# The middle stage of a two-block transformer layer: each tile's chain laid over three rounds of the loop where it had two

## What was changed

The loop has one more round. T_b and V of a tile come three rounds after its O, where they came two rounds after. Within a round TensorE's order was T_a(i-1), O(i), T_b(i-2), F(i-1), V(i-2), QP; it becomes T_b(i-3), O(i), T_a(i-1), V(i-3), QP, F(i-1). ScalarE's order was turn a, turn b, deviation a, deviation b, V's eviction, QP's evictions; it becomes turn b, turn a, deviation a, V's eviction, QP's evictions, deviation b. VectorE, GpSimd, the DMA issues, the buffers and the count of instructions are as before.

```diff
--- before.py
+++ after.py
@@ -645,11 +645,12 @@
                     t.wait_ge(sem["pcv"], 32)
                     t.wait_ge(sem["colv"], 1)
                 t.wait_ge(sem["wo"], 64 * (q + 1))
-                for i in range(NT + 2):
-                    if 1 <= i <= NT:
-                        t.wait_ge(sem["nma"], 48 * q + 16 + i)
-                        t.wait_ge(sem["tea"], 48 * q + 16 + i - 1)
-                        transposes(4, 0).then_inc(sem["tpa"], 1)
+                for i in range(NT + 3):
+                    if i >= 3:
+                        t.wait_ge(sem["nmb"], 16 * q + i - 2)
+                        if 16 * q + i - 3:
+                            t.wait_ge(sem["teb"], 16 * q + i - 3)
+                        transposes(5, 1).then_inc(sem["tpb"], 1)
                     if i < NT:
                         t.wait_ge(sem["xo"], 16 * q + i) if 16 * q + i else None
                         if n.at("qpm"):
@@ -658,11 +659,36 @@
                             for h in range(2):
                                 m = mm(bank(h), yq(i // 4, c, (i % 4) * 128, 128), mat(O_WO, c, h * 512, 512), c)
                         m.then_inc(sem["om"], 1)
-                    if i >= 2:
-                        t.wait_ge(sem["nmb"], 16 * q + i - 1)
-                        if 16 * q + i - 2:
-                            t.wait_ge(sem["teb"], 16 * q + i - 2)
-                        transposes(5, 1).then_inc(sem["tpb"], 1)
+                    if 1 <= i <= NT:
+                        t.wait_ge(sem["nma"], 48 * q + 16 + i)
+                        t.wait_ge(sem["tea"], 48 * q + 16 + i - 1)
+                        transposes(4, 0).then_inc(sem["tpa"], 1)
+                    if i >= 3:
+                        if i == 3:
+                            t.wait_ge(sem["wvp"], 16 * (q + 1))
+                        t.wait_ge(sem["teb"], 16 * q + i - 2)
+                        if 16 * q + i - 3:
+                            t.wait_ge(sem["ve"], 16 * q + i - 3)
+                        if n.at("qpm"):
+                            t.wait_ge(sem["qe"], n.at("qpm"))
+                        for c in range(8):
+                            for h in range(2):
+                                m = mm(bank(6 + h), xt(c, (i - 3) * 128, 128), mat(O_WVP, c, h * 512, 512), c)
+                        m.then_inc(sem["vm"], 1)
+                        if (i - 3) % 4 == 3:
+                            s = (i - 3) // 4
+                            if s == 0 and q:
+                                t.wait_ge(sem["wq"], 16)
+                            t.wait_ge(sem["xo"], 16 * q + min(i + 1, NT))
+                            for oc in range(8):
+                                k = n.up("qpm")
+                                if oc == 2:
+                                    t.wait_ge(sem["ve"], 16 * q + i - 2)
+                                if oc >= 4:
+                                    t.wait_ge(sem["qe"], k - 4)
+                                for c in range(8):
+                                    m = mm(bank((0, 1, 6, 7)[oc % 4]), mat(O_MQK, c, oc * 128, 128), xt(c, s * 512, 512), c)
+                                m.then_inc(sem["qpm"], 1)
                     if 1 <= i <= NT:
                         if i == 1:
                             t.wait_ge(sem["wm"], 16 * (q + 1))
@@ -673,32 +699,6 @@
                             for h in range(2):
                                 m = mm(bank(2 + h), xt(c, (i - 1) * 128, 128), mat(O_M, c, h * 512, 512), c)
                         m.then_inc(sem["fm"], 1)
-                    if i >= 2:
-                        if i == 2:
-                            t.wait_ge(sem["wvp"], 16 * (q + 1))
-                        t.wait_ge(sem["teb"], 16 * q + i - 1)
-                        if 16 * q + i - 2:
-                            t.wait_ge(sem["ve"], 16 * q + i - 2)
-                        if n.at("qpm"):
-                            t.wait_ge(sem["qe"], n.at("qpm"))
-                        for c in range(8):
-                            for h in range(2):
-                                m = mm(bank(6 + h), xt(c, (i - 2) * 128, 128), mat(O_WVP, c, h * 512, 512), c)
-                        m.then_inc(sem["vm"], 1)
-                        if (i - 2) % 4 == 3:
-                            s = (i - 2) // 4
-                            if s == 0 and q:
-                                t.wait_ge(sem["wq"], 16)
-                            t.wait_ge(sem["xo"], 16 * q + min(i + 1, NT))
-                            for oc in range(8):
-                                k = n.up("qpm")
-                                if oc == 2:
-                                    t.wait_ge(sem["ve"], 16 * q + i - 1)
-                                if oc >= 4:
-                                    t.wait_ge(sem["qe"], k - 4)
-                                for c in range(8):
-                                    m = mm(bank((0, 1, 6, 7)[oc % 4]), mat(O_MQK, c, oc * 128, 128), xt(c, s * 512, 512), c)
-                                m.then_inc(sem["qpm"], 1)
                 fence()
 
 
@@ -1071,25 +1071,25 @@
                         c.wait_ge(sem["pcm"], 16 + u + 1)
                         c.activation(out=mat(O_MQK, u // 2, (u % 2) * 512, 512), in_=bank(u % 4), func=AF.Copy).then_inc(sem["pcv"], 1)
 
-                for i in range(NT + 2):
+                for i in range(NT + 3):
+                    if i >= 3:
+                        turn(1, 5, i - 3)
                     if 1 <= i <= NT:
                         turn(0, 4, i - 1)
-                    if i >= 2:
-                        turn(1, 5, i - 2)
                     if i < NT:
                         deviation(0, i % 2)
-                    if 1 <= i <= NT:
-                        deviation(1, (i - 1) % 2)
-                    if i >= 2:
+                    if i >= 3:
                         c.wait_ge(sem["vm"], n.up("vm"))
-                        c.activation(out=mat(O_VB, i - 2, 0, 1024), in_=ps[:, 3072:4096], func=AF.Copy).then_inc(sem["ve"], 1)
-                        if (i - 2) % 4 == 3:
-                            if i == 5 and q == 0:
+                        c.activation(out=mat(O_VB, i - 3, 0, 1024), in_=ps[:, 3072:4096], func=AF.Copy).then_inc(sem["ve"], 1)
+                        if (i - 3) % 4 == 3:
+                            if i == 6 and q == 0:
                                 c.wait_ge(sem["colv"], 1)
                             for oc in range(8):
                                 c.wait_ge(sem["qpm"], n.up("qpm"))
-                                c.activation(out=yq((i - 2) // 4, oc), in_=bank((0, 1, 6, 7)[oc % 4]), func=AF.Identity,
+                                c.activation(out=yq((i - 3) // 4, oc), in_=bank((0, 1, 6, 7)[oc % 4]), func=AF.Identity,
                                              bias=qbias[:, oc:oc + 1]).then_inc(sem["qe"], 1)
+                    if 1 <= i <= NT:
+                        deviation(1, (i - 1) % 2)
                 fence()
```

## The program it belongs to

```python
x = x + attn_a(layernorm(x), w_q, w_k, w_v, w_o)      # 16 heads, rotary, softmax, then @ w_o.T
x = x + ffn(layernorm(x), G1_R, G2_R, G1_I, G2_I, ...)  # complex product, the real 1024x1024 matrix M, plus bias
x = x + attn_b(layernorm(x), Wqkv, bqkv, Wproj, bproj, gamma)  # one head of width 1024, scores times a decay mask
x = x + ffn(layernorm(x), G1_R, G2_R, G1_I, G2_I, ...)
# x: (16, 2048, 1024) float32; layernorm: (x - mean) / sqrt(var + 1e-5)
```

## The kernel as it stood

| what | value |
|---|---|
| time, median of 3 runs (lowest to highest) | 2644.11 us (2596.38 to 2887.41) |
| the profiled execution, its own time | 2579.55 us |
| its span, slowest core (all cores) | 2577.9 us (2569.4 to 2577.9) |
| TensorE busy | 2294.3 us, 89% of the span |
| ScalarE, VectorE, GpSimd busy | 55%, 48%, 16% |
| chain that ended last, share on TensorE | 75% |
| granted TensorE clock, 768 to 850, 850 to 930, 930 to 1010 us | 0.92, 1.00, 0.98 |
| idle of TensorE just before each of its groups in the last two rounds, first sequence | 1.53, 0.30, 1.51, 1.51 us |
| idle of TensorE before the O that follows a QP (912.27 us) | 0.48 us, until ScalarE L1091 |

### Profiler output for the unedited kernel

The page is one execution under the profiler, slowest core; times in us unless marked ns, Lnnn a source line. Parts: engine busy times, 40 slices in busy tenths (PEclk is TensorE's granted clock), DMA queues, the critical chain, the costliest instruction groups (busy, mean ns, idle before and its releaser), DMA issues.

```text
span 2577.9 us, 46759 instructions; the slowest of 8 cores (2569.4 to 2577.9 us)
## 1 busy us (share of the span) xinstructions
PE 2294.3 (89%) x16408; PEld 1131.5 (44%) x16408; DVE 1234.5 (48%) x1680; ACT 1416.4 (55%) x1755; POOL 413.1 (16%) x410
## 2 busy tenths in 40 slices
PE   3759989999888998999974799999987899999997
PEld 2325545554334444444433355555533444444443
DVE  4747756666425442222234466666654544222223
ACT  5319979999932333222216399999998233322221
POOL 5038800000003321111120000000000333101111
PEclk8879989999989999999986899999999899999999
DMA  8444430004411120111135120200050321011111
GB/s 186 70 141 135 129 67 18 18 17 79 107 74 67 66 74 33 43 48 54 53 84 154 29 41 17 41 18 18 18 115 1 131 74 67 33 42 50 50 57 66
DMA packets 61743, 166.63 MB, mean 65 GB/s; under 512 B 13522, under 2 KB 29906, under 8 KB 59604
## 3 DMA queue, kind: packets, MB, share of 16 engines
q1 hardware_dynamic: 51028, 119.60, 14.1%
q0 software_dynamic: 10496, 44.05, 8.5%
HBM read 130.04 MB, written 39.85 MB: 66 GB/s over the span
## 4 chain that ended last, share of the span: by engine, by line
PE 75%; DVE 8%; POOL 4%; issue 4%; DMA 3%; ACT 2%; SPq 2%; DVEq 0%; ACTq 0%; POOLq 0%
PE ps L441 40%; PE ps L539 25%; PE ps L527 8%; DMA arena<-x 2%; PE ps L445 2%; POOL arena L389 1%; DVE bnst L772 1%; POOL arena L387 1%; SPq L197 1%; DMA arena<-bexp 1%; SPq L215 1%; ACT arena L1019 1%; DVE arena L817 1%; POOL arena L396 0%; DMA arena<-wqkv_a 0%
## 5 line engine op out<-in xcount | busy, mean ns | idle before, releaser
L441 PE MATMUL ps<-arena 128*128 128x512 bf16 (+1 forms) x5392 | 1206.5, 382 | 55.1 <-DVEq L765 15.5
L1065 ACT ACTIVATE arena<-ps 128x1024 bf16<-128x1024 f32 x1024 | 997.9, 1025 | 167.4 <-PE ps L527 156.6
L539 PE MATMUL ps<-arena 64*128 64x512 bf16 (+1 forms) x7296 | 910.2, 359 | 32.5 <-DMA arena<-wqkv_a 12.6
L441 PEld LDWEIGHTS ps<-arena 128*128 128x128 bf16 x5392 | 497.0, 100 | 616.1 <-issue 100.6
L539 PEld LDWEIGHTS ps<-arena 64*128 64x128 bf16 x7296 | 393.6, 94 | 405.4 <-issue 262.3
L527 PE MATMUL ps<-arena 64*128 64x512 bf16 x2048 | 412.8, 385 | 48.5 <-DMA arena<-arena 28.3
L1011 ACT ACTIVATE rstd<-mv,cpool 128x1 f32<-128x1 f32 x128 | 37.4, 292 | 347.2 <-DVE mv L776 287.7
L895 DVE RECIPROCAL arena<-arena 128x512 f32<-128x512 f32 x64 | 214.6, 3353 | 7.0 <-DVE arena L890 0.5
L445 PE MATMUL ps<-identb,arena 128*128 128x128 bf16 x1024 | 87.5, 235 | 136.5 <-ACT arena L1040 94.8
L772 DVE BATCH_NORM_STATS2 bnst<-arena 128x6 f32<-128x512 f32 x256 | 164.7, 685 | 90.0 <-DMA arena<-x 45.5
L527 PEld LDWEIGHTS ps<-arena 64*128 64x128 bf16 x2048 | 122.1, 95 | 188.5 <-issue 127.4
(11 more groups left out here) (108 smaller groups left out, 1277.9 us busy)
## 6 DMA issues: line engine op xcount, KB each, us to landing
arena<-x SPq DMA_DIRECT2D x64, 512.0 KB, 4.1
arena<-arena SPq DMA_DIRECT2D x512, 32.0 KB, 1.9
xscr<-arena SPq DMA_DIRECT2D x32, 512.0 KB, 2.6
arena<-xscr SPq DMA_DIRECT2D x32, 512.0 KB, 3.7
out<-arena SPq DMA_DIRECT2D x32, 512.0 KB, 2.6
arena<-wqkv_a POOLq DMA_DIRECT2D x8, 1536.0 KB, 14.5
arena<-aexp POOLq DMA_DIRECT2D x32, 256.0 KB, 3.4
arena<-bexp POOLq DMA_DIRECT2D x32, 256.0 KB, 3.6
```

Source lines behind the costliest of these rows:

```text
L441: return t.matmul(out, lhsT, rhs, start=(c == 0), stop=(c == last), skip_group_check=True)
L539: i = t.matmul(banks[w], l_[hf * 64:hf * 64 + 64, :], r_[hf * 64:hf * 64 + 64, :], start=start, stop=stop, tile_position=(hf * 64, 0), ski ...
L1065: c.activation(out=bv(O_P + (k % 6) * 2048, 1024), in_=ps[:, b * 512:(b + 2) * 512], func=AF.Exp, scale=0.125).then_inc(sem["ex"], 1)
```

## Expected

The prediction took TensorE to bound the middle loop away from its ends. Its terms, 7 + 5 - 2.5 - 1.5 = 8 us per sequence, made 16 us for two, 0.6% above 2,580 us; it put the time at 2612 us, range 2583 to 2665.

## Measured

New time over old: 1.0087, so slower.

| | before | changed |
|---|---|---|
| time, median of 14 runs each | 2589.92 us | 2634.54 us |
| lowest | 2580.41 us | 2602.36 us |
| ratio | | 1.0087, 95% interval 1.0063 to 1.0111 |
| the profiled execution (span of its slowest core) | 2579.55 us (2577.9) | 2604.58 us (2603.0) |
| median span of the eight cores of that execution | 2573 us | 2596 us |

The medians are spread by executions in which the cores of one die ran at a lower clock (up to 2925 us before, 2927 changed); the ratio leaves those out, and 0.87% of some 2582 us is 22.5 us.

What follows compares the result with a forecast made beforehand.

Steps and rivals of the forecast that it cites:

- the right wait: Middle loop: V waits each round for turn b, which ScalarE does after deviation b; 0.6 us in some 12 rounds.
- the step that failed: End of the forecast: from 16 us for two sequences, 0.6% above the profiled 2,580 us, to 2612 us, as timed runs lay higher.
- The steady term: Rounds away from the loop's ends: V waits 0.6 us in each of some 12 rounds, 7 us per sequence.
- The last rounds: Last three rounds: V(13) and V(14) wait some 4 us each, V(15) 1.5; about 5 us more than before.
- The gains: Loop's start: about 2.5 us back as O(1) avoids tile 0's norm wait; three O after a QP: 1.5 us back.
- The rival: All 32 rounds: new gaps lower the clock, 1.75 us each, 56 us, some 2655 us or more; slower by over 2%: 0.08.

## Looking back

### Why the prediction was wrong: the right wait, terms too small, and a time set against the wrong base

The kernel became 0.87% slower (ratio 1.0087, 1.0063 to 1.0111), 22.5 us. **The cause is ScalarE's order.** The change put the feed-forward product F at the end of a round, and left the deviation that follows it (deviation b) in front of the next round's copy of transposes out of PSUM (turn b). That copy has its input long since, but ScalarE stands idle 5.53 us ahead of the deviation, for statistics of an F that has only just ended, and the value product V on TensorE waits for the copy. With the deviation moved behind the copy, and nothing else touched, V's steady gaps of 0.71 us were gone, and the kernel took 2562.97 us, 0.9927 of the kernel before (0.9907 to 0.9948). The prediction had this wait right; its terms were mis-sized, and the step that failed is the last one, from a sum that said slower to a time below the one that it had for the kernel before.

- **The mechanism was foreseen and is shown.** The prediction said that V would wait in every round for a copy held up by the deviation, that the last rounds would show the wait in full, and that the start and the places behind a query product would give some of it back. All four are in the trace. The Trainium skill, page "PSUM — Partial Sum Buffer", section "Engine vs sequencer instructions", states that ScalarE's, VectorE's and GpSimd's queues are strictly first in, first out. The trace agrees: the copy began at 889.17 us, right behind the deviation's second instruction (0.20 us from 889.06), though its transposes had ended at 885.92.
- **The steady term was too small: 7 us forecast per sequence, 10.8 measured.** The sum had 0.6 us in 12 rounds; the round went from 11.25 to 12.12 us, 0.87 us, and rounds 3 to 15 are 13. It left out the hand-over from ScalarE to TensorE: the copy ended at 890.17 us and V began at 890.53, 0.36 us later.
- **The last rounds were too small: 5 us forecast, 8.2 measured.** The prediction put V's three last waits at some 4, 4 and 1.5 us; they took 4.51, 4.61 and 1.95. Idle there went from 4.85 us (1.53, 0.30, 1.51, 1.51) to 11.07 (4.51, 4.61, 1.95), +6.2 us; the lower clock behind the gaps cost 3.8 us (32 matmuls in 9.22 us, 16 in 5.30, against 7.07 and 3.61), where it had cost 1.7 before (8.75 against 7.07). The prediction named the clock here but gave it no price of its own.
- **The gains were too small as well: 2.5 us at the start, 4.7 measured; 1.5 us behind the query products, 2.0 measured.** Tile 1's output product no longer waits behind tile 0's norm, 4.90 us, but 1.48 us, until VectorE's add has read the banks that it writes. The idle of the start fell by 2.5 us (6.61 to 4.12), just as forecast; the other 2.2 us is the clock, priced at nothing: the 32 matmuls and eight transposes that had taken 8.82 and 1.01 us behind the 4.90 us gap are back at the pace of 7.07 and 0.61. All terms together: 8 us forecast per sequence, 12.3 measured in the first and 11.2 in the second. That the sum came this near is partly luck: in the first sequence its losses were 7.0 us too small and its gains 2.7.
- **The step that turned the forecast round is the last: from a sum to a time.** The sum said 16 us, 0.6% slower than the profiled 2580 us, thus 2596. The time put down was 2612 us, with the remark that timed runs lay higher, but the stated time of before was 2644.11 us, and against that 2612 is 1.2% faster, the opposite of the sum. That median came from three runs between 2596 and 2887 us; 14 runs gave 2589.92. The change had to be applied to one base, or given as a ratio, 1.006.
- **The rival, that gaps lower the clock in all 32 rounds (2655 us), did not come about in the steady rounds.** Its price came from 32 matmuls in 8.82 us behind a 4.90 us gap, but the 16 matmuls ahead of that gap had already taken 6.14 us instead of 3.62, so that gap is not shown to have lowered the clock. With a gap of 0.5 to 0.7 us in each, the granted clock stayed at 1.00, the 2.4 GHz level, from round 3 to round 15, and 32 matmuls took 7.07 us as before. The Trainium skill, page "TensorE: Matmul & The Clock Gate", section "A second HAM failure mode: psum-queue depth-cycling", describes, for another kernel, short idles between groups of matmuls that make the clock swing; no such swing shows here with gaps of 0.7 us about 12 us apart. Where gaps of 4.51 and 4.61 us stood, in the last rounds, the granted clock was 0.81.
- **Neither the third round nor F's place costs the time by itself.** With the third round alone, in the old order, steady rounds kept their 11.25 us; it lost 5.9 us in the first sequence, nearly all at the two ends, and there too a copy of transposes stood behind a deviation on ScalarE (a 3.23 us gap). With the third round and F at the end both kept and the deviation moved, steady rounds are at 11.25 us too and the sequence is 7.1 us shorter than before. With the deviation moved for the last two tiles alone, the time came back to that of before (0.9997, 0.9965 to 1.0028), with 0.71 us gaps still in the steady rounds: ends and steady rounds add up, each about half of what the full move gives back. F at the end without the third round was not run.

### What to carry to other kernels

When a producer is moved to the end of a round, look on every other engine at the small instruction that waits for it: it should go behind all work that is already ready, since an engine that takes its list in order makes ready work wait for it. Here one such instruction pair, 0.6 us long, stood behind 5.5 us of idle on ScalarE in a round and cost TensorE 0.87 us, and moving it turned a loss of 0.87% into a gain of 0.73%. And a forecast from a sum of durations belongs on one base: add it to the profile's own time, or state it as a ratio, and never mix the base of the rows with that of the timed runs.

### What the runs showed of the hardware

A gap does not by itself tell whether TensorE's clock falls. Ahead of the last value product all three kernels with F at the end of the round have a gap of 1.94 or 1.95 us. The 80 matmuls behind it took 19.11 us in the kernel with the deviation moved for all tiles, and 17.43 us, the full pace, in the changed kernel and in the one with the last two tiles moved, though in the latter the gaps ahead were the same to 0.01 us, 1.03, 1.48 and 1.94. Both sequences show this. One thing differs before these gaps: with the deviation moved for all tiles TensorE was busy without a break through rounds 3 to 15 (187.7 of 187.7 us), with the last two tiles moved it stood idle for 0.5 to 0.7 us in each of these rounds (busy 189.8 of 198.5 us). Whether that made the difference is not shown.
